# Two rounded matrix products in place of one float32 product in a mixture-of-experts stage

## The diff under test

The matrix of the third product is split like the others (8 more chunks), and its high and low parts are laid side by side for each block of hidden columns. The turned hidden rows are split into a high part (ScalarE) and a low part (VectorE). The high part is multiplied with both parts of the matrix in one matmul of 512 columns, the low part with the high part of the matrix in one of 256 columns, and the two halves of the result are added (ScalarE copies one, VectorE adds the other). The parts of the matrix take twice the room of the matrix; they lie where X was, so the residual rows are written to DRAM in the tokens stage and read back in the stages of the second layer. Other buffers take the room beside X in the stages where it is free.

```diff
@@ -55,9 +55,10 @@
 CHUNK = DC * FF
 SHARED_CHUNKS = 2 * EXPERTS
 KV_CHUNK = SHARED_CHUNKS + 3
-OUT_CHUNK = KV_CHUNK + 1
+EXPERT_OUT_CHUNK = KV_CHUNK + 1
+OUT_CHUNK = EXPERT_OUT_CHUNK + EXPERTS
 CHUNKS = OUT_CHUNK + 1
-PAIR_LOADS = 10
+PAIR_LOADS = 12
 OUT_COLUMNS = DC * (D + EXPERTS)
 
 
...
@@ -65,6 +66,8 @@
 
     if c < SHARED_CHUNKS:
         return [(0, io["w_swiglu_e" if c % 2 else "w_in_e"][c // 2])]
+    if c in range(EXPERT_OUT_CHUNK, OUT_CHUNK):
+        return [(0, io["w_out_e"][c - EXPERT_OUT_CHUNK])]
     if c < OUT_CHUNK:
         return [(0, io[("w_in_shared", "w_swiglu", "w_out_shared", "w_kv")[c - SHARED_CHUNKS]])]
     return [(0, io["wo"]), (DC * D, io["router"])]
...
@@ -930,10 +935,16 @@
     eng.dma_start(to, k["io"]["split"][n, part]).then_inc(k["pair_in"][n // 4], 16)
 
 
-def load_out(eng, k, e):
-
-    eng.dma_start(k["we_out"][:, e, :].bitcast(F32).rearrange("p (c f) -> p c f", f=D),
-                  k["io"]["w_out_e"][e].rearrange("(c p) f -> p c f", p=P)).then_inc(k["pair_in"][e // 2], 16)
+def load_out(eng, k, part, e):
+
+    to = k["we_out"][:, 1 - part, e, :].bitcast(F32)
+    eng.dma_start(to, k["io"]["split"][EXPERT_OUT_CHUNK + e, part]).then_inc(k["pair_in"][e // 2], 16)
+
+
+def load_out_rests(eng, k, e):
+
+    eng.wait_ge(k["x_out"], 16 * (e + 1))
+    load_out(eng, k, 1, e)
 
 
 def phase_tokens(k):
...
@@ -1053,6 +1065,12 @@
                 def load_highs(*chunks):
                     for n in chunks:
                         load_part(sp, k, 0, n)
+
+                def store_rows(b):
+
+                    sp.wait_ge(s_used, 2 + 2 * (b + 1))
+                    sp.dma_start(io["residual"][b], k["X"][:, TB * b:TB * b + TB, :].rearrange("p t d -> p (t d)")
+                                 ).then_inc(k["x_out"], 16)
 
                 def load_lows(*chunks):
                     for n in chunks:
@@ -1080,24 +1098,36 @@
                     if i == 3:
                         load_lows(*range(13))
                         for e in range(3):
-                            load_out(sp, k, e)
+                            load_out(sp, k, 0, e)
+                    if i > 4:
+                        load_out_rests(sp, k, i - 5)
+                    if i > 3:
+                        store_rows(i - 4)
 
                 sp.wait_ge(y_ok, 2 * BLOCKS)
                 load_highs(0, 1, 2, 3)
                 load_lows(13)
+                load_out_rests(sp, k, 3)
+                store_rows(4)
                 sp.wait_ge(gated_ok, FC * (BLOCKS - 1))
                 load_highs(4, 6)
+                load_out_rests(sp, k, 4)
+                store_rows(5)
                 sp.wait_ge(scaled_ok, TOP_K * TB * (BLOCKS - 1))
-                load_out(sp, k, 3)
+                load_out(sp, k, 0, 3)
                 sp.wait_ge(pad_ok, 1)
                 for e in range(EXPERTS):
                     at = sp.value_load(end_row[0:1, e:e + 1], min_val=e * REGION, max_val=e * REGION + TOK)
                     sp.dma_start(io["slots_in"][bass.ds(at, P), :], zeros[:, :]).then_inc(pads_out, 16)
+                load_out_rests(sp, k, 5)
+                store_rows(6)
                 sp.wait_ge(gated_ok, FC * BLOCKS)
                 load_highs(5, 7, 8, 9)
                 sp.wait_ge(scaled_ok, TOP_K * TB * BLOCKS)
                 sp.wait_ge(table_step, TABLE_STEPS)
                 sp.wait_ge(s_ok, 2 * BLOCKS)
+                sp.wait_ge(k["x_out"], 16 * (BLOCKS - 1))
+                store_rows(BLOCKS - 1)
                 sp.wait_ge(scattered, 16 * TOP_K * TILES)
                 sp.wait_ge(spare_ok, 16)
                 sp.wait_ge(pads_out, 16 * EXPERTS)
...
@@ -1479,19 +1509,19 @@
         (wi_hi, wg_hi), (wi_lo, wg_lo) = (
             [k[name][:, :, :].rearrange("p (e m) (c f) -> p m e c f", m=2, c=DC)[:, m] for m in range(2)]
             for name in ("we_hi", "we_lo"))
-        wo = k["we_out"][:, :, :].bitcast(F32).rearrange("p e (f d) -> p e f d", f=FC)
+        wo = k["we_out"][:, :, :, :].rearrange("p s e (f d) -> p e f s d", f=FC)
         rows = sb("slot_rows", [P, 2, ROW], F32)
         home = sb("home_row", [P, 2, 1], I32)
         xT_hi, xT_lo = sb("slot_xT_hi", [P, DC, P], F32R), sb("slot_xT_lo", [P, DC, P], F32R)
         silu = sb("slot_silu", [P, FF], F32)
         h = sb("slot_h", [P, FF], F32)
-        hT = sb("slot_hT", [P, FC, P], F32)
+        hT_hi, hT_lo = sb("slot_hT_hi", [P, FC, P], F32R), sb("slot_hT_lo", [P, FC, P], F32R)
         y = sb("slot_y", [P, 2, D], F32)
-        ps_x, ps_h, ps_y = ps("ps_xT", [P, DC, P]), ps("ps_hT", [P, FC, P]), ps("ps_slot_y", [P, D])
+        ps_x, ps_h, ps_y = ps("ps_xT", [P, DC, P]), ps("ps_hT", [P, FC, P]), ps("ps_slot_y", [P, 2, D])
         ps_m, ps_g = ps("ps_slot_mid", [P, 2, FF]), ps("ps_slot_gated", [P, 2, FF])
         rows_in, y_out = sems(k, "slot_rows_in", "even odd"), sems(k, "slot_y_out", "even odd")
-        x_ok, x_high, x_low, mid_ok, gated_ok, silu_ok, h_ok, hps_ok, hT_ok, yps_ok, y_ok = sems(
-            k, "slot", "x_ok x_high x_low mid_ok gated_ok silu_ok h_ok hps_ok hT_ok yps_ok y_ok")
+        x_ok, x_high, x_low, mid_ok, gated_ok, silu_ok, h_ok, hps_ok, hT_high, hT_low, yps_ok, y_half, y_ok = sems(
+            k, "slot", "x_ok x_high x_low mid_ok gated_ok silu_ok h_ok hps_ok hT_high hT_low yps_ok y_half y_ok")
         home_ok = sem(k, "experts_home_ok")
 
         with nc.Block(no_gpsimd_drain=True) as block:
...
@@ -1526,8 +1556,9 @@
                 load_part(sp, k, 0, 15)
                 load_part(sp, k, 1, 15)
                 load_next(4)
-                load_out(sp, k, 6)
-                load_out(sp, k, 7)
+                for e in (6, 7):
+                    load_out(sp, k, 0, e)
+                    load_out_rests(sp, k, e)
                 load_next(5)
                 with sp.Fori(2, SLOT_TILES // 2 - 1) as n:
                     for j in range(2):
...
@@ -1569,15 +1600,22 @@
                     wait_past(act, gated_ok, i)
                     act.activation(xT_hi[:, :, :], ps_x[:, :, :], ACT.Copy).then_inc(x_high, 1)
 
+                def hidden(i):
+                    act.wait_ge(hps_ok, i + 1)
+                    wait_past(act, yps_ok, i)
+                    act.activation(hT_hi[:, :, :], ps_h[:, :, :], ACT.Copy).then_inc(hT_high, 1)
+
                 def result(i, j, n):
                     act.wait_ge(yps_ok, i + 1)
                     wait_past(act, y_out[j], 16 * n)
-                    act.activation(y[:, j], ps_y[:, :], ACT.Copy).then_inc(y_ok, 1)
+                    act.activation(y[:, j], ps_y[:, 0], ACT.Copy).then_inc(y_half, 1)
 
                 def body(i, j, n):
                     act.wait_ge(mid_ok, i + 1)
                     wait_past(act, h_ok, i)
                     act.activation(silu[:, :], ps_m[:, j], ACT.Silu).then_inc(silu_ok, 1)
+                    if not is_first(i):
+                        hidden(i - 1)
                     if not is_last(i, SLOT_TILES):
                         turned(i + 1, 1 - j)
                     if not is_first(i):
@@ -1585,14 +1623,19 @@
 
                 turned(0, 0)
                 over_blocks(act, SLOT_TILES, body)
+                hidden(SLOT_TILES - 1)
                 result(SLOT_TILES - 1, 0, SLOT_TILES // 2)
 
             @block.vector
             def _(dve):
-                def turned(i, j):
-                    dve.wait_ge(hps_ok, i + 1)
-                    wait_past(dve, yps_ok, i)
-                    dve.tensor_copy(hT[:, :, :], ps_h[:, :, :]).then_inc(hT_ok, 1)
+                def hidden_rest(i):
+                    dve.wait_ge(hT_high, i + 1)
+                    dve.tensor_tensor(hT_lo[:, :, :], ps_h[:, :, :], hT_hi[:, :, :].bitcast(F32), ALU.subtract
+                                      ).then_inc(hT_low, 1)
+
+                def result(i, j):
+                    dve.wait_ge(y_half, i + 1)
+                    dve.tensor_tensor(y[:, j], ps_y[:, 1], y[:, j], ALU.add).then_inc(y_ok, 1)
 
                 def x_rest(i, j):
                     dve.wait_ge(x_high, i + 1)
@@ -1600,16 +1643,19 @@
 
                 def body(i, j, n):
                     if not is_first(i):
-                        turned(i - 1, 1 - j)
+                        hidden_rest(i - 1)
                     dve.wait_ge(silu_ok, i + 1)
                     dve.wait_ge(gated_ok, i + 1)
                     dve.tensor_tensor(h[:, :], silu[:, :], ps_g[:, j], ALU.mult).then_inc(h_ok, 1)
                     if not is_last(i, SLOT_TILES):
                         x_rest(i + 1, 1 - j)
+                    if not is_first(i):
+                        result(i - 1, 1 - j)
 
                 x_rest(0, 0)
                 over_blocks(dve, SLOT_TILES, body)
-                turned(SLOT_TILES - 1, 0)
+                hidden_rest(SLOT_TILES - 1)
+                result(SLOT_TILES - 1, 0)
 
             @block.tensor
             def _(pe):
@@ -1632,18 +1678,21 @@
 
                 def turn_h(i, j):
                     pe.wait_ge(h_ok, i + 1)
```

(74 more changed lines are left out.)

## The program it belongs to

```python
def _L0_ffn_ref(x_bsD, router_DE, w_in_shared_FD, w_out_shared_DF, w_swiglu_FD, w_in_eDF, w_swiglu_eDF, w_out_eFD):
    ...
    scores_aE = x_aD @ router_DE
    topv_aK, topi_aK = jax.lax.top_k(scores_aE, TOP_K)
    ...
    routed_in_EaD = x_aD[None, :, :] * gates_Ea[:, :, None]
    mid_EaF = jnp.einsum('ead,edf->eaf', routed_in_EaD, w_in_eDF)
    sw_EaF = jnp.einsum('ead,edf->eaf', routed_in_EaD, w_swiglu_eDF)
    h_EaF = jax.nn.silu(mid_EaF) * sw_EaF
    out_EaD = jnp.einsum('eaf,efd->ead', h_EaF, w_out_eFD)
    ...
x = x + _L0_attn_ref(_layernorm(x, axis=-1), ...)
x = x + _L0_ffn_ref(_layernorm(x, axis=-1), ...)
x = x + _L1_attn_ref(_layernorm(x, axis=-1), L1_attn_W)
x = x + _L1_ffn_ref(_layernorm(x, axis=-1), ...)
```

## Baseline

| what | value |
|---|---|
| time, median of 3 (lowest, highest) | 1767.63 us (1760.2, 1767.86) |
| the profiled execution: its time, its span | 1765.9 us, 1764.0 us |
| mean granted TensorE clock | 0.96 |
| busy: PE, DVE, ACT, POOL | 91%, 54%, 54%, 25% |
| third product of the experts, PE | 568 records, 136.4 us, mean 383 ns |
| transposed hidden rows, DVE copy | 71, 49.1 us, mean 692 ns |
| result rows, ACT copy | 71, 27.3 us, mean 384 ns |
| first to last record of the third product | 885.2 to 1255.2 us |

### Its profile

One profiled execution on the slowest core, in us unless ns is written; L12 is line 12 of the kernel. 1 busy time (PEld: TensorE's weight loads), 2 busy tenths in 40 slices (PEclk: granted clock), 3 DMA queues, 4 the chain that ended last, 5 costly groups with the idle time before them and its releaser, 6 DMA issues. The chain is left out here.

```text
span 1764.0 us, 30802 instructions
## 1 busy us (share of the span) xinstructions
PE 1607.4 (91%) x10249; PEld 1106.3 (63%) x10250; DVE 950.5 (54%) x1846; ACT 946.4 (54%) x1521; POOL 443.6 (25%) x495
## 2 busy tenths in 40 slices
PE   6979999999999948998699999999579987997998
PEld 5833332333333327887578888888468976896887
DVE  6726565655454446777423333333356555655785
ACT  5679999999999924444222222222143334343432
POOL 0111121121111113556312222222343013001665
PEclk9989999999999978999899999999789988998999
DMA  7882854954732048213631111111312020000001
GB/s 238 232 211 88 214 143 127 234 130 128 148 62 43 19 157 294 93 58 134 196 124 48 54 48 54 48 50 51 129 36 73 1 72 1 1 1 4 25 24 48
DMA packets 88019, 169.40 MB, mean 96 GB/s; under 512 B 13504, under 2 KB 47808, under 8 KB 84768
## 3 DMA queue, kind: packets, MB, share of 16 engines
q1 hardware_dynamic: 80856, 147.03, 29.6%
q0 software_dynamic: 7056, 20.95, 3.6%
HBM read 96.67 MB, written 71.26 MB: 95 GB/s over the span
## 5 line engine op out<-in xcount | busy, mean ns | idle before, releaser
L802 ACT ACTIVATE probs<-ps_s 128x1024 f32<-128x1024 f32 (+3 forms) x640 | 511.8, 938 | 12.0 <-PE ps_s L865 9.1
L882 PE MATMUL ps_o<-probs,V 128*17 128x512 f32 (+3 forms) x2560 | 292.1, 535 | 1.6 <-POOL probs L790 1.6
L790 POOL TENSOR_SCALAR_AFFINE_SELECT probs<-probs 128x512 f32<-128x512 f32 x128 | 92.2, 726 | 432.9 <-ACT probs L802 431.8
L1595 DVE COPY slot_hT<-ps_hT 128x512 f32<-128x512 f32 x71 | 49.1, 692 | 196.6 <-PE ps_hT L1637 196.6
L865 PEld LDWEIGHTS ps_s<-Q_even,K_even 50*128 50x128 f32 x640 | 55.4, 186 | 133.3 <-ACT probs L802 118.2
L1645 PE MATMUL ps_slot_y<-we_out,slot_hT 128*128 x568 | 136.4, 383 | 2.2 <-issue 1.4
L2133 POOL TENSOR_TENSOR h_lo<-h,h_hi 128x512 fp32r<-128x512 f32 x64 | 89.5, 1415 | 178.8 <-DVE h L2179 178.8
L865 PE MATMUL ps_s<-Q_even,K_even 50*128 50x512 f32 (+3 forms) x640 | 124.1, 444 | 10.4 <-DMA Q_even<-shift_parts 8.2
L865 PEld LDWEIGHTS ps_s<-Q_odd,K_odd 50*128 50x128 f32 x640 | 54.9, 183 | 123.3 <-ACT probs L802 117.4
L865 PE MATMUL ps_s<-Q_odd,K_odd 50*128 50x512 f32 (+3 forms) x640 | 122.8, 439 | 0.3
L2017 ACT ACTIVATE probs<-ps_s,neg_row_max 128x512 f32<-128x512 f32 (+2 forms) x80 | 49.4, 623 | 120.0 <-DVE neg_row_max L1979 120.0
(11 more groups left out here) (268 smaller groups left out, 3962.5 us busy)
## 6 DMA issues: line engine op xcount, KB each, us to landing
weight_parts<-weight_hi SPq DMA_DIRECT2D x20, 512.0 KB, 4.4
weight_parts<-weight_lo SPq DMA_DIRECT2D x20, 512.0 KB, 5.1
we_hi<-weight_parts SPq DMA_DIRECT2D x20, 512.0 KB, 8.3
we_lo<-weight_parts SPq DMA_DIRECT2D x18, 512.0 KB, 14.1
slot_rows<-slots_in SPq DMA_DIRECT2D x71, 128.5 KB
qk_parts<-qk_hi SPq DMA_DIRECT2D x32, 256.0 KB, 4.8
qk_parts<-qk_lo SPq DMA_DIRECT2D x32, 256.0 KB, 5.1
we_hi<-attended_parts SPq DMA_DIRECT2D x16, 512.0 KB, 5.7
```

Source lines behind the costliest of these rows:

```text
L790: pool.affine_select(out=block_of, in_=block_of, compare_op=ALU.is_ge, fill=0.0, base=0, pattern=[[0, HG], [1, P]], channel_multiplier=-1) ...
L802: act.activation(probs[:, at % PROB_BUFS, 2 * p:2 * p + 2, off:BT], ps_s[:, s % SCORE_BUFS, :, off:BT], ACT.Exp).then_inc(exp_ok, 1)
L882: last = pe.matmul(ps_o[32 * h:32 * h + DH + 1, s % 2, off:BT], k["V"][:, group, SEQ_TILES * b + t, h, :], probs[:, at % PROB_BUFS, h, off ...
L1595: dve.tensor_copy(hT[:, :, :], ps_h[:, :, :]).then_inc(hT_ok, 1)
```

## A guess before measuring

The prediction took TensorE, busy 80.00 of 80.00 us, to bound the experts stage. Product -24, stall +9, weight chunks +1 and residual rows +2 summed to -12 us, giving 1755 us, with 1743 to 1768 holding it 8 times in 10.

## On the chip

Run time went up by 0.98%.

| | kernel before | changed kernel |
|---|---|---|
| time, median (lowest to highest) | 1767.62 us (1760.2 to 1767.86), 4 runs | 1784.49 us (1782.44 to 1786.13), 4 runs |
| ratio to before, 95% interval | | 1.0098 (1.0073 to 1.0124) |
| span of the profiled execution | 1764.0 us | 1780.4 us |
| a tile of the experts stage, by turns | 5.19 and 5.19 us | 5.16 and 5.51 us |

A forecast was written before the change was run, and what follows sets the result against it.

The forecast's parts named there:

- The array's share: Experts stage, third product on TensorE: 1.74 us falls to 1.40 us, 0.34 us less per tile, 24 us over 71 tiles.
- The stall: Experts stage, before the next tile's first matmul: the next rows' low part comes later, about 0.13 us per tile, 9 us.
- Outside the stage: Outside the experts stage: about 1 us for further weight chunks in attention, about 2 us for residual rows read back.
- the eight further weight chunks: In attention, where ScalarE bounds and VectorE is half idle: extra chunks of the split matrix cost about 1 us.
- the residual rows coming back: Before the first key block: residual rows return with the routed ones, half as many bytes again, about 2 us.
- The sum: Whole kernel: -24 + 9 + 1 + 2 = -12 us.
- The strongest way to the other side: Experts stage: slot fetches after a later scatter bound at about 5.3 us a tile, kernel 1778 us; no separate chance given.

## Looking back

### Why the prediction was wrong

The change was forecast to gain 12 us (1755 us, 1743 to 1768) and lost 17 us (1784.49 against 1767.62 us).

**The main cause.** TensorE's matmul array was given less work, but its instruction stream was given more, and the stream became the bound of a tile. Between the third product and the next tile's first matmul the stream runs the branch of the loop in every second tile (0.21 us, 0.39 us with what goes with it), reads the number of the expert (0.30 us) and works out addresses, about 1.0 us from the start of the read to the first weight load. Before, four float32 matmuls covered this: they hold the array for 1.7 us and need four addresses. After, there are eight shorter matmuls and eight addresses at 0.124 us each, with one more wait for data in the middle of them. The array then stands idle 0.24 us in one step and 0.53 us in the next, and after such a gap the second matmul of the tile starts 0.34 us after the first and not 0.23 us. With no expert number read and no address worked out from it (expert 0's matrices for every tile) the same kernel took 1749.0 us, 0.9911 of the kernel before, and a tile took 4.86 us in place of 5.16 and 5.51 by turns. So the register work costs 5.33 - 4.86 = 0.47 us per tile, 33 us over 71 tiles, and turns the gain into a loss. How the 0.47 us divide between reads and addresses was not measured. Nor was it settled why the stream runs no further ahead: in one tile of the changed kernel it has no register record between 1104.83 and 1105.72 us and only then reads the expert number for the third product, 1.44 us before that product starts.

**The array's share: right.** The prediction said that eight float32 passes of 1.74 us give way to 1.40 us of rounded matmuls, 0.34 us less per tile. A tile took 5.19 us in the kernel before and 4.86 us in the changed kernel without the reads: 0.33 us.

**The stall: this is the step that failed.** The prediction put a stall of "about 0.13 us per tile, 9 us" on the added work of ScalarE and VectorE, by way of the low part of the next rows. The stall measured 0.47 us per tile, and it was not that one: the low part was there 0.56 and 0.86 us ahead of the next tile's first matmul. Even without the gaps, at 4.86 us a tile, it was there 0.33 us ahead, against 0.47 us in the kernel before. So its lead shrank by 0.14 us, where the prediction had it shrink by 0.6 us. The rows said that TensorE was busy in 80 of 80 us, and I took that to mean that only the array could bound it. The share says nothing of how close the instruction stream is behind. In the kernel before, the stream had worked out the next tile's first address 0.53 us before the array had issued the last pass of the third product, and in the step with the branch only 0.29 us before. The change spent more than that: 0.33 us less array time and 0.5 us more of addresses. In the changed kernel the address comes 0.14 and 0.49 us after the last matmul has been issued. ScalarE and VectorE do have a part, in another way than predicted: the stream stops at the wait for the low part of the turned hidden rows, and four addresses, the read and the arithmetic come after it. In the changed kernel this part is small. The stream stood at the wait for 0.03 us on average in one step and 0.09 us in the step with the branch (0.2 us at most), so earlier data would win back no more than about 0.06 of the 0.47 us per tile; this is worked out from the trace and was not tried. It is close to becoming the bound, though. With three more addresses behind this wait the stream stood there for 0.60 us in the median tile, the kernel took 1804.95 us, and a tile took 5.70 in place of 5.33 us on average.

The Trainium skill, in Perfetto Trace Analysis, section Sequencer Loop, says that control instructions are executed by the sequencer itself while engine instructions are pushed into a queue. The trace agrees: a register instruction with a wait holds up those behind it in the stream, by 0.60 us with three more addresses behind the wait. The Trainium skill, in Perfetto Trace Analysis, section Sequencer-only Instruction, says that the wait is not part of the record. The trace agrees here too: the address instruction that waits has a record of 0.05 us and starts right after the subtraction it waits for (1107.23 after 1107.19 us).

**Outside the stage: the size was off.** The prediction gave 1 us to the eight further weight chunks and 2 us to the residual rows coming back. With the float32 product put back and all the new memory traffic kept, the kernel took 1773.27 us beside 1765.8 us for the kernel before; the ratio is 1.0050 (1.0025 to 1.0076), which makes 9 us. Without the residual rows' stores and reloads and without the loads of the low parts it took 1768.12 us, and 1.0020 (0.9999 to 1.0041) was left, about 3.5 us, which does not exclude the 1 us predicted. The first block of the second layer, the 2 us of the prediction, came out so: TensorE waited 17.05 us for it in place of 14.92. What was missed lies ahead of the experts stage. Five of the profiled kernels have all the new traffic there, and two have none of it. TensorE's first matmul of the tokens stage ran at 650.3 to 654.5 us (mean 652.6) with the traffic and at 650.7 and 648.9 us without, and the first rows of the experts stage were transposed at 876.8 to 880.5 us (mean 878.5) with it and at 873.4 and 868.0 us without. So about 3 us were lost before the tokens stage and about 5 us in it. The two profiles without the traffic lie 5.4 us apart themselves, so these sizes are rough. That the stores of the residual rows and the doubled matrix compete there with the loads of the weights is likely and not shown: with the further chunks alone the first rows were transposed at 876.1 us.

**The sum.** -24 + 9 + 3 was predicted. By the measurements it is -23 for the array, +33 for the stream, and +9 outside: +19, against 17 measured. So the stall was missed by 24 us and the traffic by 6.

**The strongest way to the other side** was named as the loop of transfers by which the slot rows of a later tile are fetched only after a scatter. It did not bind: TensorE waited 0.3 us in all for slot rows between 920 and 1240 us, and 1.3 us in the kernel whose tile takes only 4.86 us. The side came out as that rival had it, and for another reason.

### What to carry to other kernels

Before making matmuls shorter or more numerous in a loop with addresses from registers, lay the engine's own register, read and branch records beside its matmuls, and see how far they run ahead: a busy share of 100% does not tell whether 0.5 us of slack or none is left. Count the register work that follows the last wait for data before the next product, and keep it small: long matmuls last did not help here, as they put three more addresses behind the wait. Where an operand is given up to make room for another, measure its trips to DRAM by a kernel that has the new traffic alone: here it cost 9 us where 3 were forecast, and most of that not where the rows come back.

### What the runs showed of the hardware

- In TensorE's stream, a matmul of the third product, whose matrix lies at an address from a register, takes 0.124 us of address work, as long as a 256-column rounded matmul takes on the array (0.12 us). A read of one number from on-chip memory takes 0.30 us, and about 1.0 us with the arithmetic, the bound check and the waits up to the first weight load.
- With the loop's branch and both reads of a tile placed between two short transposes and the third product, where before one read stood ahead of that product and the other behind it, the step with the branch grew in both kernels: 6.68 us in place of 5.51, and 6.15 in place of 5.19. In the changed kernel the stream reached its branch only as the last matmul ahead of the transposes was being issued (1115.23 us), and TensorE then stood idle for 1.54 us. In the kernel before it reached it three matmuls earlier, and TensorE still stood idle for 0.82 us, as the branch, both reads and the first address took 2.15 us of the stream. What held the stream back was not settled.
- Rounded matmuls of 512 and 256 columns in one accumulation ran at the pace that they have by themselves: four of each took 1105.18 - 1103.69 = 1.49 us with the turn from float32 transposes in it.
